# Gates with four stationary columns, one-hots from column numbers kept in PSUM, and VectorE's first piece of a lot moved ahead of its products

## The chip, the cores and the metric

The kernel runs on one core of a Trainium2 chip. The time is the device time of one execution, in microseconds (us). The kernel before takes 3032.1 us, the median of three runs (3027.15 to 3045.53). One execution more was profiled: it took 3039.23 us, of which 3037.3 us lie between its first and its last instruction (the span).

## The reference

6250 nodes of 256 numbers, and 206,250 edges with their self loops. One layer: a normalised copy of x goes through a graph attention (four heads of 64) and through a linear attention with its own feed-forward ("mix" below); both are added to x. The result goes through a mixture of four experts, two of which are chosen for each node by a softmax gate, with a shared network beside them. Cut to what matters here:

```python
# graph attention: for every edge i <- j, and a head
e   = leaky_relu(alpha_src[i] + alpha_dst[j], 0.2)
att = exp(e - m[i]) / segment_sum(exp(e - m[i]), i)
out = segment_sum(att * Wh[j], i)
# gate of the experts
gates = softmax(x @ gW + gb)            # [nodes, 4]
topv, topi = top_k(gates, 2)
topw = softmax(topv)
```

## The kernel before

Up to about 500 us the edges are sorted by target node and the dense parts of attention and mix are prepared. The rest, the stage that this change is in, works through the sorted edges in **lots** of eight tiles of 128 edges; the trace has 234 of them, numbered from 0, and VectorE weighs one more. Each engine runs its own program, and semaphores alone tie the programs together:

- GpSimd (POOL) gathers the rows of the edges from a table in DRAM, one indirect DMA of 128 rows for each tile (L991), into six buffers. It waits for a lot's buffer until TensorE's sums of the lot six before are done (`s_sum`).
- TensorE (PE) does for lot n, in this order: `by_node` of lot n+1 (L1048), a first piece, `sums` of lot n (L1054, L1065: one matmul for each tile adds the weighted rows to their nodes, by a one-hot matrix; the transposes of lot n+2's one-hots, L1035, stand between the sixth and the seventh), and a second piece. `by_node` waits until VectorE has multiplied lot n (`s_mul`) and ScalarE has copied lot n+1's turned one-hots.
- VectorE (DVE) does in the body for lot n: `weigh` of lot n+1 (L1485 to L1491: the scores, which wait for `by_node` and for the gathered rows), `select` of lot n+2 (L1475: a one-hot of 128x128 for each tile, by comparing the row of column numbers 0 to 127 with the edge's place), `products` of lot n+1 (L1502: four multiplications of gathered rows by their weights, read from PSUM), a first piece, and a second.
- ScalarE (ACT) copies finished sums out (L1259), takes the exponentials of `weigh`'s scores twice (L1248 into PSUM for the products, L1249 into the gathered rows, whose last four columns become the sums of weights), then a first piece, the copy of the turned one-hots (L1244), and a second piece.

The **pieces** are the other work of the layer, cut into twelve slots for a batch of 512 nodes: lot l of six (0 to 5) takes slots 2l (first piece) and 2l+1 (second). Six lots in a row carry the expert network of one batch (`piece`), the next six carry the mix part of the next (`mix`), and then come lots without pieces, plain ones, until the next batch of nodes is complete. A batch has about 18 lots, and there are eleven full batches in that loop, and a twelfth whose expert network stands alone at the end, without lots. An engine's pieces wait for other engines' pieces: in slot 2 of the experts VectorE makes a variance, ScalarE its root, and VectorE goes on in slot 3. In slot 4 TensorE turns the normalised rows (L1121), ScalarE copies them (`xT`, L1299, L1300), and TensorE makes the gate's scores (L1128, with 128 stationary columns and 4 moving ones) and the first layer of the shared network (`dense`, L1084, 512 moving columns). VectorE takes the scores up in slot 5 (L1563). A float32 matmul shows in the trace as two instructions ("passes" below).

Of the kernel before, what the change touches and what calls it, by code (L numbers as in the profile page):

```python
# [22 lines left out]
P = 128  # L23
# [698 lines left out]
def stage_edges_and_feed_forward(nc, A, sh):  # L722
# [4 lines left out]
    with ctx:  # L727
# [8 lines left out]
        wgt_psum = scores_bank[:, TILES * PIECE:TILES * (PIECE + H)].rearrange("p (t h) -> p t h", h=H)  # L736
# [44 lines left out]
        gW, gb = sb("gW", [P, 2, NE]), sb("gb", [1, NE])  # L781
# [22 lines left out]
            "f_p1", "f_h1", "f_p2", "f_h2", "f_q1", "f_he1", "f_q2", "f_he2", "f_wb", "f_hw", "f_o", "f_x", "f_out"))  # L804
        s_pool, s_set, s_ff, s_bn = sem("f_pool"), sem("f_set"), sem("f_dve"), sem("f_bn")
# [99 lines left out]
        def _(sp):  # L905
# [25 lines left out]
            for l in range(LOTS):  # L931
# [12 lines left out]
                     (gb[:, :], A["L0_ffn_gb"].rearrange("(a o) -> a o", a=1))]  # L944
# [80 lines left out]
        def _(pe):  # L1025
# [86 lines left out]
            def piece(slot, it, copies):  # L1112
# [3 lines left out]
                if slot == 4:  # L1116
# [6 lines left out]
                    pe.wait_ge(s_xT, turn + 1)  # L1123
                    for u in range(blocks):
                        us = slice(P * u, P * u + P)
                        for i, (left, right) in enumerate(((xT[:, 0, us], gW[:, 0, :]), (xT[:, 1, us], gW[:, 1, :]),
                                                           (ones_row[:, :], gb[:, :]))):
                            last = t.matmul(f2[:, NE * u:NE * u + NE], left, right, start=i == 0, stop=i == 2)  # L1128
                    last.then_inc(s_lg, 1)
                    for m in range(2):  # L1130
                        dense((f0, f1)[m][:, 0:w], [(sW1[:, k, P * m:P * m + P], xT[:, k, 0:w]) for k in range(2)], s_p1)
# [96 lines left out]
            transposes(0, 0)  # L1228
            by_node(0, 0, blocks_of(0))
            transposes(0, 1)  # L1230
# [5 lines left out]
        def _(act):  # L1236
# [9 lines left out]
            def weights(it, l):  # L1246
                act.wait_ge(s_d, number(it, l) + 1)
                s.activation(wgt_psum, e[:, :, :], ACT.Exp)  # L1248
                s.activation(gathered[:, l, :, C:TB], e[:, :, :], ACT.Exp).then_inc(s_p, 1)  # L1249
# [40 lines left out]
            def piece(slot, it, copies):  # L1290
# [6 lines left out]
                elif slot == 4:  # L1297
                    act.wait_ge(s_ftr, turn + 1)
                    s.copy(xT[:, 0, 0:w], f0[:, 0:w])  # L1299
                    s.copy(xT[:, 1, 0:w], f1[:, 0:w]).then_inc(s_xT, 1)  # L1300
                    for m in range(2):
                        act.wait_ge(s_p1, turn * 2 + m + 1)
                        hidden(h1[:, m, 0:w], (f0, f1)[m][:, 0:w], sb1[:, m:m + 1], s_h1)
# [78 lines left out]
        def _(dve):  # L1382
# [8 lines left out]
            def new_chain():  # L1391
                done[0] = 0
                dve.sem_clear(s_dve)
# [55 lines left out]
            new_chain()  # L1449
            step(v.tensor_copy(ident_bf[:, :], ident[:, :]))  # L1450
# [17 lines left out]
            def select(it, l):  # L1468

                n = number(it, l)  # L1470
                wait_freed(dve, s_sum, n - 2 if not isinstance(n, int) or n > 2 else 0)
                dve.wait_ge(s_col[l], 16 * it + 16)
                within = col[l][:, :, :, :].rearrange("p g k w -> p (g k) w")[:, :, 1:2].bitcast(F32)
                for t in range(TILES):
                    last = v.tensor_scalar(onehot[:, l % 3, t, :], iota_row[:, :], within[:, t, :], None,  # L1475
                                           ALU.is_equal)
                last.then_inc(s_sel[l], 1)
# [15 lines left out]
            def products(it, l):  # L1493
                dve.wait_ge(s_p, number(it, l) + 1)
                for g in range(GROUPS):
                    product(it, l, g)
# [8 lines left out]
            def lot(it, l, piece):  # L1505
                weigh(*after(it, l, 1))
                select(*after(it, l, 2))
                products(*after(it, l, 1))
                piece(2 * l)
                piece(2 * l + 1)  # L1510
# [229 lines left out]
```

## Time and profile before

| | |
|---|---|
| median of three runs | 3032.1 us |
| the profiled execution, its span | 3039.23 us, 3037.3 us |
| PE busy | 2190.5 us (72%) |
| DVE busy | 1941.3 us (64%) |
| POOL busy | 2056.7 us (68%) |
| ACT busy | 876.2 us (29%) |
| mean granted TensorE clock | 0.832 of 2.4 GHz |
| share of the chain that ended last | PE 37%, DVE 30%, issue 8%, POOL 5% |

No engine is busy for the whole span. The chain that ended last is followed back from the last instruction, at each step to what released it: it goes to and fro between PE and DVE. POOL's busy share leaves out the time in which it issues a DMA, so the share alone does not say how full POOL is. What a lot costs differs with its pieces, so lots are read one kind at a time.

### The profile page before, as it was taken

How to read it: one execution, taken by the hardware profiler on the slowest of the kernel's cores; microseconds unless marked ns; L12 is line 12 of the kernel's file. 1: busy time of each engine (PE TensorE's matmuls, PEld its weight loads, DVE VectorE, ACT ScalarE, POOL GpSimd, SP SyncE). 2: the span in 40 equal slices, each digit the busy share in tenths (PEclk: the TensorE clock that was granted, in tenths of full speed). 3: DMA queues.
4: the chain of work that ended last, by engine and by line, in shares of the span. 5: the costliest groups of instructions: out<-in, count | busy, mean ns of one | idle time of the engine just before them, and what ended most of it. 6: DMA issues, size and time to landing. Idle time of an engine off the chain costs nothing.

```text
span 3037.3 us, 42027 instructions
## 1 busy us (share of the span) xinstructions
PE 2190.5 (72%) x10817; PEld 1519.4 (50%) x10818; DVE 1941.3 (64%) x5690; ACT 876.2 (29%) x1680; POOL 2056.7 (68%) x2150
## 2 busy tenths in 40 slices
PE   0004992677787797877978879788778797787877
PEld 0002551455555565555655556555545565555554
DVE  8996551676756757567475584755856656676574
ACT  8202440233223223222232222322223223232232
POOL 0057776776777776777767777677777776777760
PEclk6557996788979888897888888888979888898887
DMA  6001222443444453444434444344444444453471
GB/s 193 0 4 40 71 70 72 123 118 102 107 113 120 108 129 96 113 119 102 123 94 114 115 101 124 94 108 127 99 106 128 108 124 98 108 128 100 126 86 14
DMA packets 271793, 305.60 MB, mean 101 GB/s; under 512 B 164498, under 2 KB 211112, under 8 KB 271336
## 3 DMA queue, kind: packets, MB, share of 16 engines
q0 software_dynamic: 98016, 251.62, 32.5%
q1 hardware_dynamic: 140098, 18.08, 4.0%
q10 hardware_dynamic: 33480, 33.36, 3.4%
q8 instruction: 112, 1.84, 0.2%
q14 instruction: 87, 0.71, 0.1%
HBM read 276.27 MB, written 26.62 MB: 100 GB/s over the span
## 4 chain that ended last, share of the span: by engine, by line
PE 37%; DVE 30%; issue 8%; POOL 5%; ACT 2%; ACTq 1%; DMA 1%; DVEq 0%; POOLq 0%; SPq 0%; another core or an unknown queue 0%
PE sum_banks L1065 11%; DVE gathered L1502 10%; PE f_banks L1084 10%; DVE onehot L1475 6%; POOL gathered L991 5%; PE f_banks L1128 2%; PE scores L1048 2%; PE f_banks L1203 2%; DVE scored L1485 2%; PE f_banks L1107 1%; PE turned L1035 1%; DVE stats L1615 1%; PE f_banks L1106 1%; PE f_banks L1109 1%; PE f_banks L1204 1%
## 5 line engine op out<-in xcount | busy, mean ns | idle before, releaser
L991 POOL DMA_INDIRECT gathered<-table,col x1872 | 1802.0, 963 | 641.9 <-issue 555.2
L1065 PE MATMUL sum_banks<-gathered,onehot 128*128 128x260 f32 x3744 | 1049.3, 429 | 0.0
L1065 PEld LDWEIGHTS sum_banks<-gathered,onehot 128*128 128x128 f32 x3744 | 750.3, 211 | 149.6 <-issue 15.9
L1502 DVE TENSOR_TENSOR gathered<-gathered,scores 128x512 f32<-128x512 f32 x940 | 580.5, 677 | 10.4 <-ACT gathered L1249 10.3
L1485 DVE TENSOR_REDUCE scored<-scores 128x64 f32<-128x192 f32 x235 | 83.4, 355 | 589.6 <-PE scores L1048 551.7
L1244 ACT COPY onehot_t<-turned 128x1024 bf16<-128x1024 bf16 x236 | 238.9, 1012 | 626.4 <-PE turned L1035 617.8
L292 POOL DMA_INDIRECT edge_list<-payload,pos x244 | 237.1, 972 | 247.2 <-DVE pos L436 170.2
L1475 DVE TENSOR_SCALAR onehot<-iota_row,col 128x128 f32<-128x128 f32 x1888 | 399.2, 300 | 1.2
L1048 PE MATMUL scores<-t,onehot_t 128*128 x1880 | 122.1, 179 | 265.7 <-ACT onehot_t L1244 113.2
L1048 PEld LDWEIGHTS scores<-t,onehot_t 128*128 128x128 bf16 x1880 | 97.8, 99 | 369.1 <-issue 361.7
L1248 ACT ACTIVATE scores<-e 128x32 f32<-128x32 f32 x235 | 47.5, 202 | 536.8 <-DVE e L1491 536.7
L1054 PE MATMUL sum_banks<-zeros 1*128 1x260 bf16 x236 | 71.5, 304 | 144.3 <-ACT acc L1259 138.0
L1035 PE MATMUL turned<-ident_bf,onehot 128*128 128x128 bf16 x1888 | 149.4, 224 | 34.3 <-DVE onehot L1475 34.1
L1035 PEld LDWEIGHTS turned<-ident_bf,onehot 128*128 128x128 bf16 x1888 | 126.8, 101 | 82.5 <-DVE onehot L1475 42.7
L687 PE MATMUL bank<-ident,y 128*128 128x128 f32 x56 | 8.2, 294 | 166.0 <-DVE y L518 166.0
L1084 PE MATMUL f_banks<-xT,wT_mix 128*128 128x512 f32 x208 | 108.3, 669 | 15.5 <-ACT xT L1357 15.5
L1259 ACT COPY acc<-sum_banks x234 | 88.0, 376 | 107.0 <-issue 100.2
L1054 PEld LDWEIGHTS sum_banks<-zeros 1*128 1x128 bf16 x236 | 21.9, 93 | 191.9 <-issue 180.8
L1084 PE MATMUL f_banks<-xT,eW 128*128 128x512 f32 (+1 forms) x208 | 91.9, 579 | 0.0
L337 DVE TENSOR_TENSOR xn_all<-xn_all 128x256 f32<-128x256 f32 (+6 forms) x132 | 88.2, 668 | 4.5
L687 PEld LDWEIGHTS bank<-ident,y 128*128 128x128 f32 x56 | 7.0, 153 | 166.7 <-issue 166.7
L338 DVE TENSOR_TENSOR xn_all<-xn_all 128x256 f32<-128x256 f32 (+6 forms) x132 | 87.2, 661 | 0.0
(325 smaller groups left out, 2655.2 us busy)
## 6 DMA issues: line engine op xcount, KB each, us to landing
gathered<-table,col POOLq DMA_INDIRECT x1880
xn_batch<-xn ACTq DMA_DIRECT2D x13, 512.0 KB, 4.3
x_all<-in_x SPq DMA_DIRECT2D x1, 6144.0 KB
x_batch<-in_x ACTq DMA_DIRECT2D x12, 512.0 KB
out<-xf ACTq DMA_DIRECT2D x12, 512.0 KB
edge_list<-xn_all SPq DMA_DIRECT2D x2, 2176.0 KB, 14.3
edge_list<-payload,pos POOLq DMA_INDIRECT x244
col<-edge_list SPq DMA_DIRECT2D x236, 8.0 KB
```

The costliest lines, as they stand in the source:

```text
L292: g.indirect_dma_start(sh["windows"], bass.IndirectOffsetOnAxis(ap=pos[:, w:w + 1], axis=0), payload[:, w * Q:w * Q + Q, :].rearrange("p e ...
L337: v.tensor_tensor(low, left, right, ALU.min).then_inc(s_dve, 1)
L991: g.indirect_dma_start(gathered[:, l, t, :], None, sh["table"], bass.IndirectOffsetOnAxis(ap=col[l][:, t // G, t % G, 0:1], axis=0)).then_ ...
L1035: last = t.transpose(turned[:, tile * P:tile * P + P], halves_of[:, l % 3, tile, :, 1], ident_bf[:, :])
L1048: last = t.matmul(scores[:, tile * PIECE:tile * PIECE + PIECE], onehot_t[:, l % 2, tile, :], t24[:, ds(blocks[tile // G], 1), :].rearrange ...
L1054: return t.matmul(sum_banks[:, bank, 0:TB].rearrange("p a w -> p (a w)"), zeros[:, 0:P], zeros[:, :], start=True, stop=False, skip_group_c ...
L1065: last = t.matmul(sum_banks[:, ds(banks_of[g], 1), 0:TB].rearrange("p a w -> p (a w)"), onehot[:, l % 3, g * G + k, :], gathered[:, l, g * ...
L1084: last = t.matmul(bank, left, right, start=i == 0, stop=i == len(pairs) - 1)
L1244: s.copy(onehot_t[:, l % 2, :, :].rearrange("p t e -> p (t e)"), turned[:, :]).then_inc(s_ot, 1)
L1475: last = v.tensor_scalar(onehot[:, l % 3, t, :], iota_row[:, :], within[:, t, :], None, ALU.is_equal)
L1485: v.tensor_reduce(scored[:, :, :], scores.rearrange("p (t c w) -> p t w c", c=3, w=2 * H), AX.X, ALU.add).then_inc(s_scored, 1)
L1502: v.tensor_tensor(value, value, wgt_psum[:, tiles, :].unsqueeze(3).broadcast_to([P, G, H, HD]), ALU.mult).then_inc(s_mul, 1)
```

## The change

Three things are changed.

1. The gate's scores: `gW` becomes the stationary side (four columns) and `xT` the moving one (512 columns), so the scores come out as rows of four partitions. ScalarE adds the bias `gb`, now a column, on the way to `wT` (a new activation), and four transposes (L1132 in the new file) put the scores back to where VectorE reads them. The first half of the shared network's first layer stands between the scores and the wait for ScalarE, the second half between that wait and the transposes.
2. The one-hots: the column numbers are copied to PSUM once, and one comparison (`tensor_tensor`) makes all eight tiles' one-hots in place of eight (`tensor_scalar`). ScalarE's first exponential is gone; VectorE copies the weights from the gathered rows to PSUM ahead of the products, and waits for that copy.
3. VectorE's first piece of a lot stands between `select` and `products`.

In the opening of the stage TensorE also turns lot 1's one-hots ahead of `by_node` of lot 0.

```diff
-        wgt_psum = scores_bank[:, TILES * PIECE:TILES * (PIECE + H)].rearrange("p (t h) -> p t h", h=H)
+        iota_psum = scores_bank[:, TILES * PIECE:TILES * PIECE + P]
+        wgt_psum = scores_bank[:, TILES * PIECE + P:TILES * (PIECE + H) + P].rearrange("p (t h) -> p t h", h=H)
...
-        gW, gb = sb("gW", [P, 2, NE]), sb("gb", [1, NE])
+        gW, gb = sb("gW", [P, 2, NE]), sb("gb", [NE, 1])
...
-                     (gb[:, :], A["L0_ffn_gb"].rearrange("(a o) -> a o", a=1))]
+                     (gb[:, :], A["L0_ffn_gb"].rearrange("(p a) -> p a", a=1))]
...
                     pe.wait_ge(s_xT, turn + 1)
+                    dense(f2[0:NE, 0:w], [(gW[:, k, :], xT[:, k, 0:w]) for k in range(2)], s_gt)
+                    for m in range(2):
+                        if m == 1:
+                            pe.wait_ge(s_gT, turn + 1)
+                        dense((f0, f1)[m][:, 0:w], [(sW1[:, k, P * m:P * m + P], xT[:, k, 0:w]) for k in range(2)], s_p1)
                     for u in range(blocks):
-                        us = slice(P * u, P * u + P)
-                        for i, (left, right) in enumerate(((xT[:, 0, us], gW[:, 0, :]), (xT[:, 1, us], gW[:, 1, :]),
-                                                           (ones_row[:, :], gb[:, :]))):
-                            last = t.matmul(f2[:, NE * u:NE * u + NE], left, right, start=i == 0, stop=i == 2)
+                        last = t.transpose(f2[:, NE * u:NE * u + NE], wT[0:NE, P * u:P * u + P], ident[0:NE, 0:NE])
                     last.then_inc(s_lg, 1)
-                    for m in range(2):
-                        dense((f0, f1)[m][:, 0:w], [(sW1[:, k, P * m:P * m + P], xT[:, k, 0:w]) for k in range(2)], s_p1)
...
             transposes(0, 0)
+            transposes(0, 1)
             by_node(0, 0, blocks_of(0))
-            transposes(0, 1)
...
                 act.wait_ge(s_d, number(it, l) + 1)
-                s.activation(wgt_psum, e[:, :, :], ACT.Exp)
                 s.activation(gathered[:, l, :, C:TB], e[:, :, :], ACT.Exp).then_inc(s_p, 1)
...
                     s.copy(xT[:, 1, 0:w], f1[:, 0:w]).then_inc(s_xT, 1)
+                    act.wait_ge(s_gt, turn + 1)
+                    s.activation(wT[0:NE, 0:w], f2[0:NE, 0:w], ACT.Identity, bias=gb[:, 0:1]).then_inc(s_gT, 1)
...
             new_chain()
+            step(v.tensor_copy(iota_psum, iota_row[:, :]))
...
-                for t in range(TILES):
-                    last = v.tensor_scalar(onehot[:, l % 3, t, :], iota_row[:, :], within[:, t, :], None,
-                                           ALU.is_equal)
-                last.then_inc(s_sel[l], 1)
+                v.tensor_tensor(onehot[:, l % 3, :, :], iota_psum.unsqueeze(1).broadcast_to([P, TILES, P]),
+                                within.broadcast_to([P, TILES, P]), ALU.is_equal).then_inc(s_sel[l], 1)
...
                 dve.wait_ge(s_p, number(it, l) + 1)
+                step(v.tensor_copy(wgt_psum, gathered[:, l, :, C:TB]))
                 for g in range(GROUPS):
                     product(it, l, g)
...
                 select(*after(it, l, 2))
+                piece(2 * l)
                 products(*after(it, l, 1))
-                piece(2 * l)
                 piece(2 * l + 1)
```

The first place is VectorE's program in a lot that carries slots 6 and 7 of the mix (L1624 to L1631 are slot 6, L1659 is slot 7; "ISA" rows are waits and semaphores). Before:

```order
L1491 TENSOR_TENSOR e<-z,scored 128x32
L1475 TENSOR_SCALAR onehot<-iota_row,col 128x128 x8
L1502 TENSOR_TENSOR gathered<-gathered,scores 128x2x256 x4
L1624 RECIPROCAL inv<-std 128x4
L1625 ISA
L1628 TENSOR_SCALAR he<-he,mv,inv 128x256 x4
L1631 TENSOR_TENSOR he<-he,ln 128x1024
L1659 TENSOR_TENSOR he<-he,ln 128x1024
```

And of the change, where line numbers are three higher:

```order
L1493 TENSOR_TENSOR e<-z,scored 128x32
L1478 TENSOR_TENSOR onehot<-scores,col 128x1024
L1627 RECIPROCAL inv<-std 128x4
L1628 ISA
L1631 TENSOR_SCALAR he<-he,mv,inv 128x256 x4
L1634 TENSOR_TENSOR he<-he,ln 128x1024
L1497 COPY scores<-gathered 128x32
L1505 TENSOR_TENSOR gathered<-gathered,scores 128x2x256 x4
L1662 TENSOR_TENSOR he<-he,ln 128x1024
```

Eight comparisons are one, slot 6 stands ahead of the products, a copy of the weights is new, and slot 7 stays behind the products.

The second place is TensorE's slot 4 of the experts, between the turning of the normalised rows and the sums. Before:

```order
L1121 MATMUL f_banks<-ident,xf 128x128 x8
L1128 MATMUL f_banks<-gW,xT 128x4 x2
L1128 MATMUL f_banks<-gb,ones_row 128x4
L1128 MATMUL f_banks<-gW,xT 128x4 x2
L1128 MATMUL f_banks<-gb,ones_row 128x4
L1128 MATMUL f_banks<-gW,xT 128x4 x2
L1128 MATMUL f_banks<-gb,ones_row 128x4
L1128 MATMUL f_banks<-gW,xT 128x4 x2
L1128 MATMUL f_banks<-gb,ones_row 128x4
L1084 MATMUL f_banks<-xT,sW 128x512 x4
```

And of the change:

```order
L1123 MATMUL f_banks<-ident,xf 128x128 x8
L1086 MATMUL f_banks<-xT,gW 4x512 x2
L1086 MATMUL f_banks<-xT,sW 128x512 x4
L1132 MATMUL f_banks<-ident,wT 128x4 x4
```

Twelve narrow matmuls become two wide ones ahead of the four of the shared network, and four transposes behind them.

## Rows read from the trace of the kernel before

**Rows 1.** Page, costliest groups: POOL's gathers (count | busy, mean ns | idle before, releasers).
```profile
L991 POOL DMA_INDIRECT gathered<-table,col x1872 | 1802.0, 963 | 641.9 <-issue 555.2
```

**Rows 2.** Timeline of POOL: first and last gather (start us, us, what, [idle before]).
```profile
503.99 1.27 POOL L991 DMA_INDIRECT gathered<-table,col  x1 [0.20 <-issue]
...
2949.17 1.04 POOL L991 DMA_INDIRECT gathered<-table,col  x1 [0.30 <-issue]
```

**Rows 3.** Waits: who waited for whom (us in total, times, longest).
```profile
POOL gathered L991 <- PE sum_banks L1065: 86.4, 71, 4.7
...
DVE scored L1485 <- DMA gathered<-table,col: 37.6, 11, 6.2
```

**Rows 4.** Timeline of one plain lot, up to the next lot's first VectorE instruction.
```profile
1776.60 0.36 DVE L1485 TENSOR_REDUCE scored<-scores 128x64 f32<-128x192 f32 x1 [0.96 <-PE scores L1048]
...
1777.55 1.69 DVE L1475 TENSOR_SCALAR onehot<-iota_row,col 128x128 f32<-128x128 f32 x8
...
1777.80 0.21 ACT L1249 ACTIVATE gathered<-e 128x32 f32<-128x32 f32 x1
1779.16 2.47 DVE L1502 TENSOR_TENSOR gathered<-gathered,scores 128x512 f32<-128x512 f32 x4
...
1782.65 0.36 DVE L1485 TENSOR_REDUCE scored<-scores 128x64 f32<-128x192 f32 x1 [1.02 <-PE scores L1048]
```

**Rows 5.** Timeline of DVE: where lots 31 and 217 are weighed.
```profile
840.78 0.36 DVE L1485 TENSOR_REDUCE scored<-scores 128x64 f32<-128x192 f32 x1 [6.24 <-DMA gathered<-table,col]
...
2802.88 0.36 DVE L1485 TENSOR_REDUCE scored<-scores 128x64 f32<-128x192 f32 x1 [5.77 <-PE scores L1048]
```

**Rows 6.** Windows: start:end, us, busy us of PE, PEld, DVE, ACT, POOL, then PEclk, DMA, GB/s.
```profile
1820.33:1826.24 5.91, 5.91 (x25) 5.77 (x25) 1.90 (x4) 0.00 (x0) 4.58 (x5) 0.50 0.48 106
1826.24:1831.58 5.34, 5.34 (x10) 2.09 (x9) 0.35 (x2) 0.69 (x1) 3.95 (x5) 0.68 0.40 109
...
1861.64:1878.16 16.52, 16.34 (x57) 11.39 (x57) 6.39 (x20) 1.36 (x3) 10.46 (x12) 0.63 0.37 89
1287.66:1299.56 11.90, 11.73 (x57) 8.84 (x57) 6.37 (x20) 1.36 (x3) 8.98 (x10) 0.89 0.41 104
```

**Rows 7.** Timeline of PE: the mix part's two dense layers of one batch.
```profile
1886.66 3.60 PE L1084 MATMUL f_banks<-xT,wT_mix 128*128 128x512 f32 x8
...
1921.75 5.39 PE L1084 MATMUL f_banks<-xT,wT_mix 128*128 128x512 f32 x8 [1.19 <-ACT xT L1357]
```

**Rows 8.** Lines by form: the nearest prices for what is new.
```profile
L1084 PE MATMUL f_banks<-xT,sW 128*128 128x512 f32 x96 | 67.8, 871 | 0.0
...
L1489 DVE TENSOR_TENSOR z<-gathered,scored 128x32 f32<-128x32 f32 x235 | 45.6, 194 | 10.5
...
L1631 DVE TENSOR_TENSOR he<-he,ln 128x1024 f32<-128x1024 f32 x26 | 31.9, 1225 | 0.9
...
L1664 DVE TENSOR_TENSOR he<-f_banks,he 128x512 f32<-128x512 f32 x26 | 16.6, 677 | 0.0
...
L1148 PE MATMUL f_banks<-ident,wgt 128*4 128x128 f32 x49 | 7.4, 271 | 1.6 <-DVE wgt L1587 1.6
L1321 ACT COPY wT<-f_banks 4x512 f32<-4x512 f32 x12 | 6.7, 559 | 0.0
```

**Rows 9.** Timeline of DVE: three waits for ACT in lots with pieces.
```profile
1815.40 0.18 DVE L1552 RECIPROCAL inv<-std 128x4 f32<-128x4 f32 x1 [0.27 <-ACT std L1296]
...
1912.90 2.48 DVE L1502 TENSOR_TENSOR gathered<-gathered,scores 128x512 f32<-128x512 f32 x4 [0.47 <-ACT gathered L1249]
...
1947.04 0.18 DVE L1624 RECIPROCAL inv<-std 128x4 f32<-128x4 f32 x1 [0.27 <-ACT std L1364]
```

**Rows 10.** Timeline: a gather that meets VectorE's instruction with two operands in SBUF.
```profile
1906.52 1.22 DVE L1653 TENSOR_TENSOR he<-he,xn_batch 128x1024 f32<-128x1024 f32 x1
1906.63 1.93 POOL L991 DMA_INDIRECT gathered<-table,col  x1 [0.30 <-issue]
```

**Rows 11.** Chain that ended last: the gates in the last batch, without lots (start us, us, what).
```profile
2994.62 5.91 PE f_banks L1128 x24
3000.53 13.87 PE f_banks L1084 x28
```

**Rows 12.** Timeline of DVE: where lot 233, the last gathered, is weighed.
```profile
2973.48 0.36 DVE L1485 TENSOR_REDUCE scored<-scores 128x64 f32<-128x192 f32 x1 [1.03 <-PE scores L1048]
```

More of the change, by code:

```diff
@@ L804, in stage_edges_and_feed_forward @@
             "f_p1", "f_h1", "f_p2", "f_h2", "f_q1", "f_he1", "f_q2", "f_he2", "f_wb", "f_hw", "f_o", "f_x", "f_out"))
+        s_gt, s_gT = sem("f_gt"), sem("f_gT")
         s_pool, s_set, s_ff, s_bn = sem("f_pool"), sem("f_set"), sem("f_dve"), sem("f_bn")
```

## The prediction

> **What bounds the kernel now.** I read POOL first. It issues 1872 gathers of 963 ns, and 555.2 us of its idle time are the issue gaps between them [rows 1]: (1802.0 + 555.2) / 234 = 10.07 us a lot. The stream runs from 504.0 to 2950.2 [rows 2], and in these 2446 us POOL waits only 86.4 us for a buffer, that is for TensorE's sums [rows 3]. So POOL is a floor: however fast the others become, the last gather ends no earlier than about 2864.
>
> The others come second. From lot 31 to lot 217, 186 lots and ten batches, VectorE's weighing goes from 840.78 to 2802.88 [rows 5], 10.55 us a lot. POOL would need 186 x 10.07 = 1873 us; the consumers take 1962. They are 89 us slower, which is nearly all that POOL waits, so what they save reaches the end until those 89 us are used up. Not everywhere: VectorE waits 37.6 us for gathers at eleven lots [rows 3], and what is saved in the plain lots ahead of such a wait only lengthens it.
>
> A plain lot takes 1782.65 - 1776.60 = 6.05 us and is a loop through VectorE [rows 4]: the scores to 1777.55, one-hots, products to 1781.63, then 1.02 us of waiting for TensorE's `by_node`. Plain lots catch up with POOL. Lots with pieces fall behind it, some because VectorE is busy throughout, some because TensorE is.
>
> **The change, part by part.** Per batch of 18 lots.
>
> *Gates.* TensorE is the bound in slot 4. The gate scores take 5.91 us at a granted clock of 0.50 (1.2 GHz), the eight passes of the shared network 5.34 us more at a mean of 0.68 [rows 6]: 11.25 together. After the change there are twelve passes of 512 columns. Eight dense ones after a similar wait took 5.39 us, eight at full clock 3.60 [rows 7], so I take 5.39 + 4 x 0.45 = 7.2. The four small transposes have 0.15 us (7.4 / 49, [rows 8]) and 0.25 us (5.91 / 24) as nearest prices; I take 0.8 us for all. ScalarE's bias pass has 0.56 us as its nearest row (L1321, [rows 8]) and lies under the four passes of 1.8 us between; if that cover were gone it would add its length. Sum 8.0, gain 3.25 us. At best all is at full clock: 12 x 0.45 + 0.6 = 6.0, gain 5.25. At worst the gate's passes stay at the low clock (0.87 us each, [rows 8]) and raise nothing: 3.5 + 5.34 + 1.0 = 9.8, gain 1.4. VectorE gets the scores later in the slot than before, but then waits for `by_node` anyway, which TensorE reaches only after two more layers.
>
> *One-hots and the copy.* From the first one-hot to the first product are 1779.16 - 1777.55 = 1.61 us [rows 4]. The new instruction handles 1024 elements with one operand in PSUM: L1631 does 1024 in 1225 ns from SBUF, L1664 does 512 in 677 ns with one PSUM operand, and 512 more at the difference of the two rows give 1225 again [rows 8]. I take 1.22, less 0.08 by which neighbours overlap (one-hots end at 1779.24, the product began at 1779.16). The copy is priced as the small z instruction, 0.19 [rows 8], and 0.03 for its wait. New: 1.36 to 1.4; gain 0.23 us wherever VectorE sets the pace. At best the copy vanishes in the overlap, gain 0.45; at worst see the first rival. ScalarE's second exponential ends at 1778.01 [rows 4], under the one-hots, so removing the first saves nothing in a plain lot. Eleven of 18 lots are VectorE's: six plain, the first two of the experts, and those of mix slots 4/5, 6/7 and 10/11. 11 x 0.23 = 2.5 us.
>
> The Trainium skill speaks against this edit: VectorE: DVE Perf Modes, "The perf-mode tier table", lets a float32 `tensor_scalar` in SBUF run at two elements a cycle, and `tensor_tensor` or anything with a PSUM operand at one. By streaming alone the edit would cost an estimated 0.53 us a lot. The trace differs in what it is made of: eight instructions of 128 columns take 1.69 us together, 0.21 each [rows 4], and of an instruction's time some 0.13 us do not grow with its columns (677 - 548 ns, [rows 8]).
>
> *The first piece ahead of the products.* On VectorE this moves work without adding any. What it hides is ScalarE's latency: 0.27 us for the root in slot 3, 0.47 us for the exponential behind a table load in slots 6/7, 0.27 us for the second root [rows 9], 1.0 us a batch. What it exposes: `by_node` now waits for products that come one piece later, and the 1.02 us until VectorE can weigh are covered only by the second piece. In VectorE's lots these are 1.2 us (slot 7, as L1631) or more. In slot 3 of the mix VectorE has no second piece, but there TensorE is busy with its own. I cost it at nothing; without cover it would be 1.0 us in each of five lots.
>
> *The rest.* The copy to PSUM in the opening is one small instruction; the bias as a column is the same one load on SP's queue, in the same place; no gather moves on POOL's.
>
> Sum: 3.25 + 2.5 + 1.0 = 6.8 us a batch. Eleven batches are 74.8, below the 89. In the last batch, which has no lots, the 5.91 and 13.87 us [rows 11] are all on the path: 3.3 more. Less the stretch that waits for gathers, 18 lots x 0.23 = 4.1. **74 us**: 3039.2 - 74 = 2965 for the profiled execution, which stood 0.2% above the median; against 3032.1 it is **2958 us**.
>
> **The floor.** With all of POOL's 86.4 us gone, lot 233 could be weighed some 2 us after the last gather instead of 23 (2973.48 against 2950.2, [rows 12]), and 3.3 us go in the last batch: 111 us, 2921. No saving on TensorE or VectorE passes that.
>
> **Rivals.**
>
> 1. *The long one-hot is slower than the eight.* If the comparison, with a PSUM operand repeated for each tile, takes two cycles an element, it is some 2.3 us, 1.1 more than assumed. The gain of 0.23 becomes a loss of 0.85 in eleven lots: -9.4 + 4.25 = 5 us slower a batch, 57 us in all, **3086**. It decides at 1.85 us (6.8 / 11 = 0.62 above 1.22). Against it: L1502 reads a PSUM operand with repeats, 512 elements in 2.47 / 4 = 0.62 us [rows 4]. 5%. By the streaming estimate from the Trainium skill's page named above, the loss would be 0.75 us a lot (0.53 and the copy), and the time 3076.
> 2. *POOL is held by the new instruction.* A gather that met L1653 took 1.93 us instead of 0.95 [rows 10]. If one such instruction in every lot did that to a gather, by 0.3 to 1.0 us, POOL's floor would move by 70 to 230 us and the gain would be gone: **3030**, or more. Against it: L1653 has both operands in SBUF, as the new one has not, and L1502, four in each lot with one operand in PSUM, leaves the mean gather at 963 ns [rows 1]. The Trainium skill (SBUF — State Buffer, "Who interferes with whom") says that a VectorE instruction with at most one SBUF input and outside the two-port modes does not contend with GpSimd. It counts the old one-hots among those that can; by it POOL would run faster, and the sum would stay, since the consumers bound it. 8%.
> 3. *The clock takes back a part.* Late in a batch's expert part the same work took 16.52 us at 0.63 in one batch and 11.90 us at 0.89 in another [rows 6]; five of eleven batches read like the first. If the six others change over as TensorE idles at other places, that costs 6 x 4.6 = 28 us, and with gates at their worst (11 x 1.85 = 20) most is lost; one of the two gives about **2982**, both 3006. 20%.
> 4. *More is saved than counted*, since small waits of TensorE for late one-hots go too, up to the floor: **2925**. 12%.
>
> **How the numbers follow.** My case, 2940 to 2975, has 55%. The range goes from the floor to the greater part of rival 3: **2920 to 3004**, with 55 + 12 + 17 = 84%. A measurement can tell about 1% (30 us) from no change. Faster by over 1%, below 3002: 55 + 12 + 17 = 84%. Slower by over 1%: rival 1 and a tenth part of rival 2, 5%. The rest, 11%, lies within 1%.
>
> **What would show it.** In the profile after: one one-hot of 1.2 us a lot, a copy of 0.2, and plain lots of 5.8 us instead of 6.05; slot 4 with four gate passes, eight of the shared network and four transposes in about 8 us, ahead of which the granted clock tells whether the gate's passes lift it; no wait of VectorE for ScalarE's exponential in slots 6/7; POOL's wait for TensorE down from 86 us to some 15, its gathers still near 950 ns. The prediction is wrong if plain lots do not shorten, if the mean gather lengthens, or if VectorE's wait for `by_node` grows in lots with pieces by what the products come later.

## The result, and the profile after

The changed kernel takes **2960.5 us** (median of four runs, 2951.2 to 2964.3) beside 3031.2 us for the kernel before in the same rounds: a ratio of 0.975, interval 0.972 to 0.979. The profiled execution took 2964.3 us, with a span of 2962.4. Forecast (2958 us) and median lie 2.5 us apart, but that is in part luck: the sum behind the forecast held errors that cancel, and the bound of the kernel changed on the way.

In the changed file the lines stand two or three lower than before: gathers L993, sums L1067, weighing L1487, one-hots L1478, the new copy L1497, products L1505, dense layers L1086. First POOL, in the page's costliest groups (count | busy us, mean ns | idle us ahead, releaser), and its last gather in the timeline (start us, us). They answer to [rows 1, 2].

```profile
L993 POOL DMA_INDIRECT gathered<-table,col x1872 | 1801.5, 962 | 572.6 <-issue 567.3
```

```profile
2880.12 0.94 POOL L993 DMA_INDIRECT gathered<-table,col  x1 [0.30 <-issue]
```

The gathers start at 504.6 us (before: 504.0), and the last one ends at 2881.1 instead of 2950.2: 69.1 us sooner. Behind it 81.3 us remain, where 87.1 remained: 5.8 us less. These two make up the 74.9 us by which the span fell. What happened in between is told by the waits (us in total, times, longest). They answer to [rows 3].

```profile
POOL gathered L993 <- PE sum_banks L1067: 4.9, 8, 2.8
...
DVE scored L1487 <- DMA gathered<-table,col: 113.2, 38, 9.7
```

POOL had waited 86.4 us for TensorE's sums and now waits 4.9. VectorE had waited 37.6 us for gathers at eleven lots, and now waits 113.2 at 38. The queue between the two is empty more often than full: POOL has become the bound. The page's chain, shares of the span by engine, says the same; before, PE had 37%, DVE 30% and POOL 5%.

```profile
POOL 31%; PE 25%; issue 13%; DVE 9%; DMA 2%; ACT 2%; ACTq 1%; POOLq 0%; DVEq 0%; SPq 0%; another core or an unknown queue 0%
```

The three parts of the change, in timelines. A plain lot (beside [rows 4]):

```profile
2699.81 0.36 DVE L1487 TENSOR_REDUCE scored<-scores 128x64 f32<-128x192 f32 x1 [0.96 <-PE scores L1050]
...
2700.76 1.22 DVE L1478 TENSOR_TENSOR onehot<-scores,col 128x1024 f32<-128x1024 f32 x1
2701.89 0.18 DVE L1497 COPY scores<-gathered 128x32 f32<-128x32 f32 x1
2702.11 2.48 DVE L1505 TENSOR_TENSOR gathered<-gathered,scores 128x512 f32<-128x512 f32 x4
2705.64 0.36 DVE L1487 TENSOR_REDUCE scored<-scores 128x64 f32<-128x192 f32 x1 [1.05 <-PE scores L1050]
```

One comparison of 1.22 us and a copy of 0.18 stand where eight comparisons stood, and the lot takes 5.83 us instead of 6.05. TensorE in slot 4 of the batch at lot 48, beside the first two rows of [rows 6]:

```profile
1040.41 3.57 PE L1086 MATMUL f_banks<-xT,gW 128*4 128x512 f32 x4 [2.87 <-ACT xT L1301]
1043.91 4.91 PE L1086 MATMUL f_banks<-xT,sW 128*128 128x512 f32 x8
1048.75 0.41 PE L1132 MATMUL f_banks<-ident,wT 4*128 4x4 f32 x4
```

From 1040.41 to 1049.16 are 8.75 us. Over the eleven batches this stretch takes 7.2 to 8.8 us, 8.0 on the mean, where it took 11.1 to 12.4, 11.5 on the mean (worked out from the two traces). The four gate passes run at 0.89 us each, the price of the low clock in [rows 8], and the first passes of the shared network too. And the lot of slots 10/11, the outputs, in the batch at lot 48 (columns as in [rows 6]):

```profile
1079.75:1092.59 12.84, 12.49 (x57) 9.23 (x57) 6.22 (x14) 1.24 (x2) 9.76 (x11) 0.84 0.43 111
```

The same batch took 16.5 us there before. In the kernel before, five of eleven batches had this lot at a granted clock near 0.63; after the change none has.

**A new wait in the tail.** The weighing of the last four lots, in VectorE's timeline:

```profile
2878.00 0.36 DVE L1487 TENSOR_REDUCE scored<-scores 128x64 f32<-128x192 f32 x1 [2.15 <-PE scores L1050]
2885.82 0.36 DVE L1487 TENSOR_REDUCE scored<-scores 128x64 f32<-128x192 f32 x1 [2.98 <-DMA gathered<-table,col]
2900.28 0.36 DVE L1487 TENSOR_REDUCE scored<-scores 128x64 f32<-128x192 f32 x1 [9.68 <-DMA gathered<-table,col]
2909.81 0.36 DVE L1487 TENSOR_REDUCE scored<-scores 128x64 f32<-128x192 f32 x1 [4.63 <-DMA gathered<-table,col]
```

Lot 233 waits 9.68 us for gathers of which the last was issued 19 us earlier. So POOL is not late here; the landing is. The last row is another case. Lot 234, the one more that VectorE weighs, gets its rows by eight gathers of two rows each (L1022), which stand behind POOL's loop and a wait for TensorE's sums, and POOL issues them from 2899.17 to 2908.44:

```profile
2899.17 1.11 POOL L1022 DMA_INDIRECT gathered<-table,col  x1 [0.21 <-issue]
...
2907.58 0.86 POOL L1022 DMA_INDIRECT gathered<-table,col  x1 [0.30 <-issue]
```

The slow landing shows in the DMA engines between 2850 and 2860 us (busy share in 40 slices, GB/s):

```profile
DMA  5897998039919939919929555995997995498975
GB/s 50 83 116 67 83 133 50 0 33 150 83 17 117 117 33 133 116 17 117 133 17 116 33 50 50 100 117 50 83 116 67 100 117 50 50 166 50 67 50 50
```

They are busy throughout and move some 80 GB/s, from lot 229 on.

### The profile page after: what moved, and what is told of

It is laid out like the page before. It is cut to its first block, busy times and chain, and to the rows that moved or that the text cites. A ratio compares the mean times of both kernels' runs of the same rounds, so it can differ in the third digit from the quotient of the medians.

```text
span 2962.4 us, 40040 instructions
## 1 busy us (share of the span) xinstructions
PE 2122.5 (72%) x10624; PEld 1440.8 (49%) x10625; DVE 1874.9 (63%) x4274; ACT 857.5 (29%) x1458; POOL 2055.8 (69%) x2150
## 4 chain that ended last, share of the span: by engine, by line
POOL 31%; PE 25%; issue 13%; DVE 9%; DMA 2%; ACT 2%; ACTq 1%; POOLq 0%; DVEq 0%; SPq 0%; another core or an unknown queue 0%
POOL gathered L993 31%; PE sum_banks L1067 9%; PE f_banks L1086 7%; DVE gathered L1505 2%; DMA gathered<-table,col 1%; PE turned L1037 1%; PE f_banks L1205 1%; DVE onehot L1478 1%; PE f_banks L1109 1%; DVE stats L1618 1%; PE f_banks L1206 1%; PE f_banks L1108 1%; ACTq L847 1%; PE scores L1050 1%; PE f_banks L1111 1%
## 5 line engine op out<-in xcount | busy, mean ns | idle before, releaser
L993 POOL DMA_INDIRECT gathered<-table,col x1872 | 1801.5, 962 | 572.6 <-issue 567.3
L1067 PE MATMUL sum_banks<-gathered,onehot 128*128 128x260 f32 x3744 | 1059.0, 432 | 0.0
L1067 PEld LDWEIGHTS sum_banks<-gathered,onehot 128*128 128x128 f32 x3744 | 756.5, 213 | 149.3 <-issue 13.7
L1505 DVE TENSOR_TENSOR gathered<-gathered,scores 128x512 f32<-128x512 f32 x940 | 582.8, 681 | 8.1
L1487 DVE TENSOR_REDUCE scored<-scores 128x64 f32<-128x192 f32 x235 | 83.7, 356 | 602.9 <-PE scores L1050 485.6
L1478 DVE TENSOR_TENSOR onehot<-scores,col 128x1024 f32<-128x1024 f32 x236 | 287.7, 1219 | 1.0
L1250 ACT ACTIVATE gathered<-e 128x32 f32<-128x32 f32 x235 | 54.0, 230 | 633.6 <-DVE e L1493 633.4
L1086 PE MATMUL f_banks<-xT,wT_mix 128*128 128x512 f32 x208 | 94.9, 599 | 18.5 <-ACT xT L1360 18.5
L1086 PE MATMUL f_banks<-xT,eW 128*128 128x512 f32 (+1 forms) x208 | 90.6, 570 | 0.0
```

The source lines that it names most:

```text
L993: g.indirect_dma_start(gathered[:, l, t, :], None, sh["table"], bass.IndirectOffsetOnAxis(ap=col[l][:, t // G, t % G, 0:1], axis=0)).then_ ...
L1067: last = t.matmul(sum_banks[:, ds(banks_of[g], 1), 0:TB].rearrange("p a w -> p (a w)"), onehot[:, l % 3, g * G + k, :], gathered[:, l, g * ...
L1086: last = t.matmul(bank, left, right, start=i == 0, stop=i == len(pairs) - 1)
L1478: v.tensor_tensor(onehot[:, l % 3, :, :], iota_psum.unsqueeze(1).broadcast_to([P, TILES, P]), within.broadcast_to([P, TILES, P]), ALU.is_e ...
L1505: v.tensor_tensor(value, value, wgt_psum[:, tiles, :].unsqueeze(3).broadcast_to([P, G, H, HD]), ALU.mult).then_inc(s_mul, 1)
```

## The experiments

Three runs take one part of the change each. The table has the mean step of ten batches (those that begin at lots 30 to 198), in us, each step from the weighing of one lot to that of the next, worked out from the timelines.

| step | before | gates (e1) | one-hots (e2) | first piece (e3) | all (after) |
|---|---|---|---|---|---|
| first, turn of the loop | 11.3 | 10.9 | 10.8 | 11.1 | 10.5 |
| slots 0/1, 2/3 | 9.1, 8.8 | 9.2, 8.9 | 8.9, 8.5 | 9.0, 8.2 | 9.8, 9.7 |
| slots 4/5 | 22.6 | 19.0 | 22.5 | 22.5 | 18.3 |
| slots 6/7, 8/9 | 11.0, 10.9 | 11.0, 11.2 | 11.0, 10.9 | 11.0, 10.9 | 11.0, 11.1 |
| slots 10/11 | 14.1 | 11.6 | 13.6 | 13.8 | 11.6 |
| mix 0/1, 2/3 | 11.9, 9.0 | 11.1, 8.9 | 11.3, 9.1 | 11.7, 8.5 | 11.0, 9.0 |
| mix 4/5, 6/7 | 10.3, 9.5 | 10.3, 9.5 | 10.1, 9.8 | 10.4, 9.1 | 10.1, 9.4 |
| mix 8/9, 10/11 | 18.6, 14.2 | 18.4, 14.1 | 18.2, 13.8 | 17.4, 13.7 | 17.3, 13.5 |
| first five plain lots | 30.2 | 30.2 | 29.2 | 30.9 | 30.3 |
| sum | 191.5 | 184.3 | 187.6 | 188.0 | 182.6 |

**e1, the gates alone.** The gate's hunks of the diff on the kernel before, no other.

> The kernel before with the gates' part of the change alone. Theory A (the gates carry most of it, and by more than the 3.25 us that I predicted): slot 4 falls by 4.3 us in each of eleven batches, and since TensorE keeps its clock through the experts, the outputs lot of five batches falls from 16.5 to about 12 us as well: 47 + 20 + 3 in the last batch = 70, cut at the 65 us that POOL really waited: about 2968 us. Rival B (gates give the 3.25 us predicted and the clock of the outputs is not theirs): 11 x 3.25 + 3.3 = 39 us, 2992. The rows that decide: the lot of slots 8/9 in batches 48, 84, 102, 120 and 180, 11 to 13 us under A, 16.5 under B.

2977.6 us, ratio 0.983 (0.977 to 0.988): 55 us. (The lot that the expectation calls slots 8/9 is that of slots 10/11.) In the profile the step of slots 4/5 fell by 3.6 us, and no batch has the slow outputs lot; its mean step went from 14.1 to 11.6. That goes with theory A, by which the clock of the outputs belongs to the gates. One trace alone would be weak evidence, but the others agree: with the old gates 16 of 44 batches have the slow lot (before, e2, e3 and e8), with the new ones none of 88 (e1, after, e4, e5, e9 to e12). Lighter expert layers move it too (e6, e7 below), so the gates are not all that sets it. The median is 10 us above A's figure: the tail's new wait of 9.7 us for lot 233 stands in e1 too. POOL's group and its waits show that it was close to its bound already:

```profile
L992 POOL DMA_INDIRECT gathered<-table,col x1872 | 1808.0, 966 | 575.4 <-issue 562.9
```

```profile
POOL gathered L992 <- PE sum_banks L1066: 12.2, 23, 5.1
```

**e2, the one-hots alone.** The long comparison, the copy, and ScalarE's first exponential gone.

> The kernel before with the long one-hot from PSUM and VectorE's copy of the weights alone (ScalarE's exponential into PSUM is gone as in the change). Theory A (0.25 to 0.35 us in each of eleven lots that VectorE bounds, ten or eleven batches): 28 to 42 us, so 2990 to 3003. Rival B (it is the one-hot's earlier end that also changes TensorE's idle places and so its clock in the outputs lot): 20 us more, 2970 to 2983. Rival C (in this kernel, without the shorter gates, TensorE bounds more lots and the one-hots give under 10 us): 3022 or more.

2997.1 us, ratio 0.988 (0.982 to 0.994): 36 us, theory A. Every plain lot is 0.2 us shorter, and a batch 3.9 us. Four of eleven batches still have the slow outputs lot, so the earlier one-hots alone don't clear it.

**e3, the order alone.** `piece(2 * l)` ahead of `products`.

> The kernel before with VectorE's first piece placed ahead of the products, and nothing else. Theory A (it hides ScalarE's latency of 1.0 us a batch): 11 us, 3020. Rival B (the later products delay the by-node scores, up to 1.0 us in five lots a batch): 3031 to 3075, slower. The three parts alone would under A add to 70 + 35 + 11 = 116 us, against 71 measured for all of them: the rest is cut off at POOL.

3006.7 us, ratio 0.992 (0.988 to 0.995): 26 us, more than twice theory A. The table shows why. Slots 2/3, mix 2/3, mix 6/7 and mix 10/11 lose 0.4 to 0.6 us each, somewhat more than ScalarE's latency. The largest piece, 1.2 us, lies in mix 8/9, where VectorE has no piece at all. TensorE there, in one batch before (first two rows) and in e3 (last two):

```profile
1151.49 1.09 PE L1193 MATMUL f_banks<-ident,he 128*128 128x128 f32 x8 [1.08 <-DVE he L1659]
1153.77 5.39 PE L1084 MATMUL f_banks<-xT,wT_mix 128*128 128x512 f32 x8 [1.19 <-ACT xT L1357]
```

```profile
1142.31 1.07 PE L1193 MATMUL f_banks<-ident,he 128*128 128x128 f32 x8
1144.92 3.70 PE L1084 MATMUL f_banks<-xT,wT_mix 128*128 128x512 f32 x8 [1.54 <-ACT xT L1357]
```

VectorE's last instruction of mix 7 comes earlier relative to the scores, so TensorE no longer waits 1.08 us for it, and the eight passes behind take 3.70 us, the price of full clock, instead of 5.39. All batches say the same. Before, eight of eleven had this step at 19 us, and TensorE waited 0.81 to 1.08 us for VectorE there; three had it at 17.4, with waits of 0.16 to 0.47 us. In e3 no wait is longer than 0.27 us, and all have 17.4. The new order also costs something, which theory A left out and rival B feared: in four of the ten batches the second plain lot waits 2.1 to 2.4 us for `by_node` instead of 0.97, so the plain lots take 0.7 us more.

The three parts alone save 7.2, 3.9 and 3.5 us a batch, 14.6 together. All of them save 8.9: the steps of slots 0/1 and 2/3 are longer in the changed kernel than in any part, since lots wait for gathers there. The table leaves out six plain lots ahead of lot 162, in which VectorE waits for gathers as well: they take 60.0 us in the changed kernel and took 47.3. So the time from lot 30 to lot 216 falls by 76.1 us, and not by ten times 8.9.

**e6 and e7, is POOL the bound now?** The same edit on both kernels; three quarters of the experts' first layers are left out.

```diff
-dense(bank[:, 0:w], [(eW1[:, e, k, :], xT[:, k, 0:w]) for k in range(2)], s_q1)
+dense(bank[:, 0:P], [(eW1[:, e, k, :], xT[:, k, 0:P]) for k in range(2)], s_q1)
```

> The changed kernel with the first layers of the four experts computed for a quarter of their columns (the rest of their outputs is left out): eight of TensorE's 512-column passes a batch become passes of 128, some 2.7 us less at full clock and up to 5.4 at half. Theory A (POOL is the bound now): over lots 31 to 217 at most the 14 us that stand between 1886.8 and POOL's 186 x 10.07 = 1873 can go, and 3 to 5 in the last batch: 2945 to 2957 us. Rival B (the consumers are still the bound): 11 x 2.7 to 5.4 = 30 to 59 us, 2901 to 2931.

> The same edit on the kernel before (the experts' first layers for a quarter of their columns, the rest left out). Theory A (there the consumers are the bound, and slots 5 to 7 of a batch are TensorE's): 2.7 to 5.4 us a batch, 30 to 59 us: 2974 to 3003. Rival B (VectorE is what those slots wait for, so shorter passes save little in either kernel): 3020 or more; e6 would then say nothing on POOL.

On the changed kernel 2957.7 us (ratio to before 0.973, 0.969 to 0.977), 2.8 us less than without the edit. On the kernel before 2968.3 us (0.976, 0.972 to 0.980), 68 us less, which is more than theory A's 59; the slow outputs lot went there too, from five batches to none. The same edit is worth 68 us before the change and 3 after. A part of that contrast is TensorE's clock, since in e6 two batches got the slow outputs lot (16.7 us) back. POOL's stream settles it. In e6 it runs from 506.4 to 2886.6 us, 2380 us where the changed kernel has 2376, with 3.7 us of waits for sums, and VectorE's waits for gathers rise from 113.2 to 166.0 us: what TensorE saves becomes waiting. In e7 POOL's waits for sums fall from 86.4 to 16.1 us, and its last gather ends at 2898.0 instead of 2950.2. That the bound has moved is shown by this, not only read.

**e11, gates and spread slots (e4) without the two other parts.**

> The kernel before with the gates' part and the spread empty slots, without the long one-hot and without the new order. Theory A (with the gates alone POOL is nearly the bound already, its real stalls in e1 were 5 us, so the two other parts bring little more, in the opening lots and in how soon the last lots follow POOL): 17 us behind e4, as e1 was behind the whole change: 2959 to 2967. Rival B (they bring nothing at all once POOL is the bound): 2944 to 2950. Rival C (they keep what they gave alone, 36 and 26 us): 2995 or more.

2966.1 us, ratio 0.976 (0.970 to 0.983), theory A: the one-hots and the order, worth 36 and 26 us alone, are worth 20 on top of the gates (e4's 2946.4 below; 12 by the two ratios). POOL's waits for sums still were 21.4 us here.

**e4 and e8, the slow landing in the tail.** The empty slots of the list all named the zero row of the table. Now they name different rows; their one-hots are zero either way.

```diff
-g.memset(pad_rows[:, :, 0].bitcast(I32), NO_TARGET).then_inc(s_fill, 1)
+g.iota(pad_rows[:, :, 0].bitcast(I32).rearrange("p (a b) -> p a b", b=P),
+       [[0, LIST // (2 * P * P)], [1, P]], base=0, channel_multiplier=48).then_inc(s_fill, 1)
```

> The changed kernel with the list's empty slots naming 128 and more different rows of the table instead of the one zero row (their one-hots are zero either way). Theory A (the last five lots, 229 to 234, gather one row over and over, and that row is what makes their gathers land at 80 GB/s instead of in pulses of over 200): the DMA share falls from 0.9 to 0.5 after 2838 us, the waits of 2.98, 9.68 and 4.63 us for gathers go, the time falls by 13 to 17 us to 2944 to 2948. Rival B (the landing is slow for another reason, or is only a wait in place of the one for POOL): 2960, with the DMA share as before.

> The kernel before with the list's empty slots naming many different rows instead of one. Theory A (the slow landing of the last lots' gathers was there before as well, at 72 to 85 GB/s, but hidden, since lot 232 was weighed some 27 us after its gathers): no change, 3027 to 3034, although the DMA share of the last 60 us of gathers falls as in e4. Rival B (the single row costs the gathers something all along, in every lot with empty slots): 13 us or more as in e4, 3018 or less.

On the changed kernel **2946.4 us** (2944.3 to 2951.0), 14 us less, in theory A's range. The DMA engines in a stretch of the same lots now work in pulses and rest between:

```profile
DMA  5100952009720095200954028751096100943009
GB/s 233 67 0 0 250 200 83 0 0 200 250 83 0 0 250 200 83 0 0 183 200 167 17 8 98 254 186 19 0 233 250 50 0 0 233 166 133 0 0 200
```

The last four lots are weighed so, where the rows of the changed kernel had 17.3 us of waits for gathers:

```profile
2871.67 0.36 DVE L1488 TENSOR_REDUCE scored<-scores 128x64 f32<-128x192 f32 x1 [2.16 <-PE scores L1051]
2877.44 0.36 DVE L1488 TENSOR_REDUCE scored<-scores 128x64 f32<-128x192 f32 x1 [0.96 <-PE scores L1051]
2883.25 0.36 DVE L1488 TENSOR_REDUCE scored<-scores 128x64 f32<-128x192 f32 x1 [1.03 <-PE scores L1051]
2892.95 0.36 DVE L1488 TENSOR_REDUCE scored<-scores 128x64 f32<-128x192 f32 x1 [4.79 <-DMA gathered<-table,col]
```

The waits of lots 232 and 233, 12.7 us, are gone. Lot 234's stays, 4.79 us where 4.63 were, against theory A: it follows POOL's late issue of these rows (here from 2882.30 to 2891.56), not the slow landing. On the kernel before the same edit gives 3036.0 us beside 3035.9 (ratio 0.9997, 0.997 to 1.002). The slow landing was there too, at 77 GB/s in the 10 us from 2920, and lay under consumers that were 23 us or more behind POOL. The change uncovered it.

**e5, the column numbers in SBUF.** Is the second rival refuted, or only avoided?

```diff
-v.tensor_tensor(onehot[:, l % 3, :, :], iota_psum.unsqueeze(1).broadcast_to([P, TILES, P]),
+v.tensor_tensor(onehot[:, l % 3, :, :], iota_row[:, :].unsqueeze(1).broadcast_to([P, TILES, P]),
```

> The changed kernel with the column numbers of the one-hot read from SBUF instead of PSUM, so that both operands of the long comparison lie in SBUF. Theory A (my second rival's mechanism, which did not show because one operand is in PSUM): a gather that meets the one-hot is held as the one that met the SBUF-only instruction of the opening was, 1.93 us instead of 0.95; one in eight, by 0.5 to 1.0 us: the mean gather goes from 962 to 1025 to 1085 ns and, POOL being the bound, 235 lots cost 120 to 235 us more: 3080 to 3195 us. Rival B (a comparison at one element a cycle does not hold POOL wherever its operands lie): mean gather 962 ns, 2960 us, within 1%.

3059.2 us (3055.1 to 3073.6), ratio to before 1.007 (1.003 to 1.010): 99 us more than with PSUM, and slower than the kernel before. The mechanism is theory A's, but its price was set too high. POOL's group among the lines, then in the timeline one one-hot that holds a gather, and one that begins together with a gather:

```profile
L993 POOL DMA_INDIRECT gathered<-table,col x1872 | 1907.9, 1019 | 570.5 <-issue 565.6
```

```profile
1168.36 1.23 DVE L1478 TENSOR_TENSOR onehot<-iota_row,col 128x1024 f32<-128x1024 f32 x1
1168.48 1.93 POOL L993 DMA_INDIRECT gathered<-table,col  x1 [0.30 <-issue]
...
1322.45 1.26 DVE L1478 TENSOR_TENSOR onehot<-iota_row,col 128x1024 f32<-128x1024 f32 x1
1322.45 0.95 POOL L993 DMA_INDIRECT gathered<-table,col  x1 [0.30 <-issue]
```

The first gather ends 0.82 us after its one-hot, whenever within it it began: over the whole trace, the 184 gathers that began inside a one-hot and ahead of its last 0.12 us end 0.81 to 0.83 us behind it. One that was under way, or began with it, is not held (157 of 159 that were under way took 0.975 us or less). So the hold is what is left of the one-hot when the gather begins, less than half on the mean: 57 ns for the mean gather, 1872 x 57 ns = 107 us on POOL.

The Trainium skill (SBUF — State Buffer, "Who interferes with whom") says that a VectorE instruction with two SBUF inputs contends with a GpSimd instruction that reads SBUF, and that one with at most one such input, outside the two-port modes, does not. The mean gathers of e5 (1019 ns) and of the changed kernel (962 ns) agree. Of the two-port modes the same section of the Trainium skill says that whoever issues first gets the shared ports for the whole instruction. The one-hot of e5 is a `tensor_tensor`, outside these modes, and there too what began first was not held.

**e9, e10 and e12, shorter holds.** In e4 some gathers still met long instructions with both operands in SBUF, and were together 27.6 us over 945 ns (sum over all gathers more than 30 ns above it). e9 cuts three of these instructions into four, e10 into two, and e12 adds four more to e9. One of the cuts:

```diff
-step(v.tensor_tensor(y, y, ln[:, gamma, :].unsqueeze(1).broadcast_to([P, BATCH, C]), ALU.mult))
+for u in range(0, BATCH, 1):
+    last = v.tensor_tensor(y[:, u:u + 1, :], y[:, u:u + 1, :],
+                           ln[:, gamma, :].unsqueeze(1).broadcast_to([P, 1, C]), ALU.mult)
+step(last)
```

> The kernel of e4 with three of VectorE's 1024-element instructions with two operands in SBUF (the factor of the layer norm, the sum with xn, the division by the weights' sums) cut into four of 256 elements. In e4 gathers that started during these three were together 22.0 us longer than the usual 945 ns. Theory A (as e5 showed, a gather is held only if it starts during such an instruction, and then to its end, so the hold grows with the square of the length): four of 0.40 us in place of one of 1.22 leave 0.43 of it, POOL, the bound, gains 12.5 us: 2929 to 2938. Rival B (VectorE's 51 instructions are 0.4 us longer, 20 us in all, in lots that VectorE sets, and that counts as much): 2944 to 2960.

> As e9, but cut into two of 512 elements. Theory A: two of 0.68 us leave 0.62 of the 22.0 us, POOL gains 8 us, VectorE loses 51 x 0.13 = 7 us where it has slack: 2936 to 2941. Rival B (what VectorE loses counts): 2945 to 2953.

> The kernel of e9 with the four other 1024-element instructions with two operands in SBUF cut into four as well. In e9 the three that were cut held gathers for 8.4 us instead of 22.0, but the uncut ones for 14.6 instead of 4.2. Theory A (the gathers met other long instructions instead, since POOL and VectorE shifted against each other): the 14.6 us fall to about 6, the excess of all gathers from 24.2 to 15 or 16 us, the time by 8 or 9 to 2932 to 2937. Rival B (VectorE, 50 instructions x 0.39 = 20 us longer once more, has no slack left): 2940 to 2955, with fewer waits of VectorE for gathers.

e9: 2942.9 us (ratio to before 0.968, 0.962 to 0.974). e10: 2944.4 (0.969, 0.962 to 0.975). Both are nearer to rival B's figures, but not by its reason: POOL's waits for sums are 4.0 us in e9 and 3.0 in e4, so VectorE's longer lots cost nothing that shows, while the uncut instructions took over. In e9 the cut ones held 8.4 us instead of 22.0, near the 0.43 of theory A; the uncut ones rose from 4.2 to 14.6, leaving 24.2 in all. e12, where those are cut too: **2939.3 us** (2930.9 to 2942.7, ratio 0.969, 0.965 to 0.974), all holds together 12.4 us. POOL's group:

```profile
L994 POOL DMA_INDIRECT gathered<-table,col x1872 | 1782.5, 952 | 573.6 <-issue 566.2
```

That is above theory A's range by 2 us in the median; the profiled execution, at 2930.9, shows the holds halved. Whether the last few microseconds are VectorE's extra work (1894.9 us busy, 1876.4 in e4) is open. e12 is the fastest version of this study, 21 us ahead of the change; its distance to e4, 7 us, is about the spread of e4 (6.7 us) and less than its own (11.8).

## Why the prediction came out as it did

*POOL as a floor: the mechanism right, the term mis-sized.* The step "with all of POOL's 86.4 us gone" took the waits as if all of them could go. They include the ordinary gap ahead of each gather, 567.3 / 1863 = 0.305 us: the 71 gathers that waited would have had 71 x 0.305 = 21.7 us of gap anyway. So about 65 us could go, and the last gather could end at about 2885, not 2864. It ended at 2881.1, 4 us sooner still, since other issue gaps, up to 1.5 us long before, are 0.3 at most now.

*The consumers as the bound: right of the kernel before, wrong of the one after.* Per batch:

| term | predicted, us | measured alone, us | what was missed |
|---|---|---|---|
| gates | 3.25 | 7.2 (e1) | 3.6 in slots 4/5, near the forecast; 2.5 in the outputs lot at a higher clock; 0.8 in mix 0/1 |
| one-hots, copy | 2.5 | 3.9 (e2) | prices exact (1.22, 0.18) and 2.4 in the eleven lots; 1.5 in slots 10/11, mix 0/1 and mix 8/9 |
| first piece | 1.0 | 3.5 (e3) | 1.2 by TensorE's wait and clock in mix 8/9; 2.1 in four lots with hidden latency; 0.7 lost in plain lots |
| sum | 6.8 | 14.6 | POOL lets 8.9 through |

I priced each edit at the instruction that it touches, and missed in two of three what TensorE's clock does behind it. With the true terms the consumers would have saved about twice 74 us. What stopped them is POOL's floor, which the prediction had placed far enough away not to matter, and the stretches that wait for gathers: it took off 4.1 us for one such stretch, and the six plain lots ahead of lot 162 alone cost 12.7.

*Slot 4: 8.0 us predicted, 8.0 measured on the mean of eleven batches.* The sum is right because two misses cancel: the twelve passes took 7.6 us on the mean instead of 7.2 (the four gate passes 3.57 of it in the batch shown, my worst price for them), and the transposes 0.41 instead of 0.8. ScalarE's bias pass, 653 ns on the mean, lay under the passes as assumed.

*The last batch: 3.3 us predicted.* From lot 234's weighing to the end are 52.6 us, where 57.7 were: 5.1.

*The tail.* "Lot 233 could be weighed some 2 us after the last gather": it was weighed 19 us after it. This is the step that left out a resource: I counted when gathers are issued, not when they land. 12.7 us of new waiting for the landing stand there, which e4 gets back (14 in the medians); another 4.6 are lot 234's late issue. The floor of 2921, corrected by 21.7 us, is about 2943, near e4's 2946.4, though not by the same parts: lot 233 is weighed 8.6 us after the last gather in e4, not 2. The forecast's low end was out of reach of this change.

*The rivals.* The first, a slow comparison, fell at 1.22 us. The second, POOL held, is real and avoided: e5. The trace also bears on the old one-hots, which the Trainium skill (SBUF — State Buffer, "Who interferes with whom") counts among the instructions that can contend: in e11, which keeps them, 98 gathers met them and lost 7.8 us in all. POOL gains less than that by their going, since its gathers then meet other instructions: all holds together are about 31 us in e11 and 27.6 in e4. The third, the clock, went the other way: the low-clock outputs lot went from five batches to none. The fourth, more saved than counted, happened too, and stopped at the nearer floor.

*So the total.* The span fell by 4.3 us up to the weighing of lot 30 and by 76.1 from there to lot 216, grew by 10.6 to lot 234, and fell by 5.1 behind it: 74.9. The forecast had eleven batches of 6.8, 3.3 in the last batch and 4.1 against. Terms half their true size, a floor some 21 us too low, and a transfer not seen: the 74 us of the forecast and the 75 of the trace are not the same microseconds, and that they agree to 1 us is luck.

## What to carry to other kernels

Before a wait is called removable, take out of it what the engine would have paid anyway: here a quarter of POOL's waits were issue gaps. When a queue between two engines is about to run empty, price the next resource behind it too, the landing of the transfers and not only their issue. And an edit that lets TensorE find its operand a microsecond sooner can be worth more than that microsecond: in mix 8/9 a wait of some 1.0 us went, and the lot became 1.7 us shorter, since the layer behind it ran at the higher clock.

## What the runs showed of the hardware

- Gathers that all name one row of the table land at some 80 GB/s with the DMA engines busy throughout; the same gathers of different rows come in pulses of 200 to 250 GB/s with pauses. e4 shows the cause: only the row numbers differ.
- A gather that begins during a VectorE instruction with two operands in SBUF ends 0.82 us after that instruction; one that began ahead of it is not held (e5). Shortening three such instructions moved most of the meetings to the uncut ones (27.6 us of holds in e4, 24.2 in e9); shortening all of them halved the holds (12.4 in e12).
- The same outputs lot takes 10.5 to 13 us, or 16.5 at a granted clock of 0.63. TensorE was busy without a gap in the two lots ahead of it, some 22 us, in all eleven batches of the kernel before and of the changed one, slow and quick alike, so idleness just ahead does not tell them apart. The kernel before had five slow batches of eleven in one execution and three in another (e8's, whose edit does nothing else there), with spans of 3037.3 and 3022.2. With the new gates there is none in eight traces of eleven batches; with the lighter experts there are two on top of the change (e6) and none without it (e7). What sets it stays open.
- TensorE's layer behind a wait for VectorE (mix 8/9) took 5.3 to 5.4 us after waits of 0.81 to 1.08 us, and 3.70 at full clock after waits of 0.47 us or less (before; e3, where none was over 0.27).
